# The node stage of a GNN layer with a top-2 mixture of experts: the router's logits out of the second matmul layer, x+h rebuilt from h on ScalarE, a ring of three PSUM banks, smaller last groups, and constants and the first expert's weights fetched in earlier stages

## The chip, the cores and the metric

The kernel runs on one core of one Trainium2 chip. Each core has five engines that run their own instruction streams and meet only at semaphores: PE (TensorE, matmuls, with PEld for the loading of its stationary operand), DVE (VectorE), ACT (ScalarE), POOL (GpSimd, which here issues indirect DMAs) and SP (SyncE, which issues plain DMAs). The metric is the device time of one execution in microseconds (us), median of several runs; lower is better.

## The reference, cut to what matters

6250 nodes with 256 features, 100000 edges with 64 features, 8 experts:

```
x  = x + h + upd                 # h = layernorm(x)
  gate = sigmoid(silu(rbf @ W1 + b1) @ W2 + b2)          # per edge
  aggr = segment_sum(gate * h[src], dst)                 # per node
  upd  = silu(concat([h, aggr]) @ U1 + c1) @ U2 + c2     # per node
f  = layernorm(x)
logits = f @ gate_w + gate_b
probs  = softmax(logits); the two largest of 8 are kept
x  = x + sum over the two chosen experts e of probs[e] * (gelu(f @ W1[e] + b1[e]) @ W2[e] + b2[e])
```

## The kernel before, in words

The program has four stages, one after the other, each closed by a barrier at which all engines meet. **normalise** computes h (stored to DRAM scaled by a constant, as `scaled_h`). **edges** walks 196 blocks of 512 edges and leaves `aggr` in SBUF, transposed. **nodes** walks 49 tiles of 128 nodes in seven groups of seven. **experts** works through the lists that nodes has written, 512 entries a block.

The node stage before, for one group k, uses two halves of buffers in turn. SP loads x and h of the group (L730, L731). PE transposes h twice, one half of its 256 features at a time (`turn`, L834, into `node_pt`), ACT copies the result out (`copy`, L790, into `node_ht`). PE computes layer 1 in two halves of 32 matmuls in all (`layer1`, L848, into `node_pz`), ACT applies silu with the bias (L796, into `node_s`). PE computes layer 2 (L855) into `node_pu`, which holds a whole group in four PSUM banks. DVE has meanwhile built x + h + c2 (`base`, L949 and L951), and adds layer 2 to it for the whole group at once (`update`, L957). It takes mean and variance (L964, L969), finds 1/std by three Newton steps (L971 to L979) and normalises (L983, into `node_f`). PE transposes the normalised rows (`turn` on `node_f`, L834), ACT copies them (`node_ft`), PE computes the logits with 28 matmuls of 8 columns (`logits`, L862), DVE and ACT compute softmax and ranks (L990 to L1022). `places` (PE, L871 to L876) counts how many nodes ahead chose the same expert, `route` (DVE, L1027 to L1035) turns that into slots, and POOL scatters each tile's rows twice into the experts' lists (L767, 14 indirect DMAs a group).

PE's order is written out by hand in `step(k)`: it runs layer 1 and 2 of group k, between them the transposes of group k+1's h and of group k-1's normalised rows, and the logits of group k-1 at the end. DVE's order is likewise by hand: shift(k-1), update(k), router(k-1), norm(k), route(k-1), base(k+1).

At the start of nodes, SP loads six constants (L719 to L724) and POOL makes masks; at its end POOL waits for the last scatters and the barrier follows (L632). The experts stage then makes a table of block counts from the list lengths (DVE, L1263 to L1277), fills the 512 rows behind each list with zeros (`tail`, L1165), loads weights (ACT's queue), splits expert 0's weights into a high and a low part (`split`, L1285 to L1289), loads the first rows (L1170), turns them (PE, L1372), rounds (ACT, L1236), subtracts (DVE, L1307), prepares the bias rows (DVE, L1293 to L1302), and only then starts its first matmul (L1382).

## Time and profile before

| | us |
|---|---|
| median of the runs | 1764.87 (1764.66 to 1769.75) |
| the profiled execution: its time | 1770.62 |
| the profiled execution: span from the first to the last instruction | 1768.9 |
| stage normalise, from the span's start | 0 to 57.2 |
| stage edges | 57.2 to 1060.5 |
| stage nodes | 1060.5 to 1338.65 |
| stage experts | 1338.65 to 1768.9 |

The span is what the trace covers; the profiled execution took 1.7 us more than it. The stages edges and nodes are bounded by their last and first instructions; the 2 us between 1058.4 and 1060.5 are the barrier between them. Times in the rows further down are counted from the span's start. A row of a timeline gives the start and the duration of a run of equal instructions, and in square brackets how long the engine was idle before it and on what it waited. A row of windows gives, for a stretch of the span, each engine's busy time, the clock granted to TensorE (1.00 is 2.4 GHz, 0.50 is 1.2 GHz), the share of the time that the DMA engines were busy, and GB/s.

### The profile page before, as it was taken

The numbers are of one execution on the slowest core, as the hardware profiler recorded it, in microseconds if no ns is written. First come the engines' busy times: TensorE is split into PE (matmuls) and PEld (weight loads), VectorE is DVE, ScalarE is ACT, GpSimd is POOL, SyncE is SP. The second block draws the span as 40 slices with busy tenths as digits, with TensorE's granted clock in tenths as the row PEclk, the third lists the DMA queues.
The fourth block names the chain that finished last, engine by engine and source line by source line (L and its number), as shares of the span: only waits on it lengthen the run. The fifth ranks groups of instructions, "written<-read, shape, count | busy, mean of one in ns | idle before, by whom it ended". The sixth has DMA issues, their size and how long they took to land. (4 is left out here: it accounts for less than half of the span.)

```text
span 1768.9 us, 35785 instructions
## 1 busy us (share of the span) xinstructions
PE 1564.4 (88%) x11530; PEld 1313.2 (74%) x11531; DVE 1301.8 (74%) x2314; ACT 1052.0 (59%) x1411; POOL 1073.8 (61%) x1022
## 2 busy tenths in 40 slices
PE   0699999999999999999999985998721999999896
PEld 0588888888888888888888873666521888888785
DVE  7688888888888888888888871667634666665664
ACT  4788888888888888888888861232200333334332
POOL 4577777777777777777777750064661454544554
PEclk9999999999999999999999997999855999999998
DMA  7666666566566665666665634253323455664554
GB/s 262 191 152 158 156 152 161 153 156 159 152 159 155 152 162 153 156 158 152 159 156 152 164 90 146 84 190 125 119 83 118 99 102 87 125 114 84 99 114 63
DMA packets 124519, 246.30 MB, mean 139 GB/s; under 512 B 21523, under 2 KB 80022, under 8 KB 123704
## 3 DMA queue, kind: packets, MB, share of 16 engines
q0 software_dynamic: 59104, 131.08, 31.2%
q1 hardware_dynamic: 57952, 105.08, 22.4%
q10 hardware_dynamic: 7418, 9.62, 1.8%
q8 instruction: 19, 0.31, 0.1%
q14 instruction: 26, 0.21, 0.0%
HBM read 200.34 MB, written 45.36 MB: 139 GB/s over the span
## 5 line engine op out<-in xcount | busy, mean ns | idle before, releaser
L376 POOL DMA_INDIRECT edge_ghs<-scaled_h,edge_src x784 | 752.1, 959 | 272.2 <-issue 238.6
L577 PE MATMUL edge_p<-edge_w2f,edge_hid 128*128 128x256 f32 x1568 | 355.7, 380 | 0.0
L577 PEld LDWEIGHTS edge_p<-edge_w2f,edge_hid 128*128 128x128 f32 x1568 | 299.7, 191 | 49.2 <-issue 0.3
L1206 POOL DMA_INDIRECT out<-exp_y,exp_index x116 | 193.2, 1666 | 228.1 <-DVE exp_y L1313 194.1
L458 DVE SCALAR_TENSOR_TENSOR edge_p<-edge_p,edge_ghs 128x1024 f32<-128x1024 f32 x196 | 241.6, 1233 | 111.4 <-ACT edge_p L402 111.4
L402 ACT ACTIVATE edge_p<-edge_p 128x1024 f32<-128x1024 f32 x196 | 197.6, 1008 | 170.6 <-PE edge_p L581 100.7
L465 DVE TENSOR_TENSOR edge_mlo<-edge_p,edge_mhi 128x1024 f16<-128x1024 f32 x196 | 238.9, 1219 | 11.3 <-ACT edge_mhi L408 11.1
L579 PE MATMUL edge_p<-edge_w2hi,edge_hhi 128*128 128x256 f32 x784 | 238.4, 304 | 0.0
L580 PE MATMUL edge_p<-edge_w2lo,edge_hhi 128*128 128x256 f32 x784 | 219.1, 279 | 0.0
L581 PE MATMUL edge_p<-edge_w2hi,edge_hlo 128*128 128x256 f32 x784 | 218.9, 279 | 0.0
L408 ACT ACTIVATE edge_mhi<-edge_p 128x1024 f16<-128x1024 f32 x196 | 200.0, 1020 | 3.1 <-DVE aggr L485 3.1
L1242 ACT ACTIVATE exp_g<-exp_p,exp_b1c 128x512 f32<-128x512 f32 x116 | 79.9, 689 | 189.5 <-PE exp_p L1384 189.5
L556 PE MATMUL edge_p<-edge_xs,edge_w1hi 128*128 128x512 f32 x392 | 171.5, 437 | 13.9 <-DVE edge_xs L445 12.4
L579 PEld LDWEIGHTS edge_p<-edge_w2hi,edge_hhi 128*128 128x128 f32 x784 | 147.9, 189 | 11.3
L557 PE MATMUL edge_p<-edge_xs,edge_w1lo 128*128 128x512 f32 x392 | 154.5, 394 | 0.0
L580 PEld LDWEIGHTS edge_p<-edge_w2lo,edge_hhi 128*128 128x128 f32 x784 | 147.8, 189 | 2.5
L581 PEld LDWEIGHTS edge_p<-edge_w2hi,edge_hlo 128*128 128x128 f32 x784 | 147.6, 188 | 0.0
L445 DVE TENSOR_TENSOR edge_xs<-edge_x,edge_xs 64x512 fp32r<-64x512 f32 x196 | 134.8, 688 | 13.7 <-ACT edge_xs L415 7.6
L1396 PE MATMUL exp_p<-exp_w2hi,exp_ghi 128*128 128x256 f32 x464 | 131.8, 284 | 13.9 <-DVE exp_glo L1343 13.9
L767 POOL DMA_INDIRECT lists<-node_f,node_ia x49 | 53.0, 1082 | 146.8 <-DVE node_ib L1035 125.0
L452 DVE TENSOR_TENSOR edge_hlo<-edge_p,edge_hhi 128x1024 fp32r<-128x1024 f32 x98 | 120.0, 1225 | 16.7 <-ACT edge_hhi L397 13.1
L1397 PE MATMUL exp_p<-exp_w2lo,exp_ghi 128*128 128x256 f32 x464 | 130.6, 281 | 0.0
(200 smaller groups left out, 3301.4 us busy)
## 6 DMA issues: line engine op xcount, KB each, us to landing
edge_x<-in_rbf SPq DMA_DIRECT2D x196, 256.0 KB, 4.6
exp_rows<-lists SPq DMA_DIRECT2D x30, 520.0 KB, 4.2
edge_ghs<-scaled_h,edge_src POOLq DMA_INDIRECT x784, 2.9
node_x<-in_x SPq DMA_DIRECT2D x7, 896.0 KB, 5.4
node_h<-scaled_h SPq DMA_DIRECT2D x7, 896.0 KB, 9.8
out<-node_x SPq DMA_DIRECT2D x7, 896.0 KB, 4.3
norm_x<-in_x SPq DMA_DIRECT2D x3, 1536.0 KB, 14.4
scaled_h<-norm_x SPq DMA_DIRECT2D x3, 1536.0 KB, 5.1
```

The lines of the kernel that those rows point to most:

```text
L376: nc.gpsimd.indirect_dma_start(out=ghs[u][:, t, :], out_offset=None, in_=scaled_h, in_offset=bass.IndirectOffsetOnAxis(ap=src[:, column:co ...
L402: nc.scalar.activation(p2[u][:], p2[u][:], ACT.Tanh, scale=0.5).then_inc(tanh_done, 1)
L408: nc.scalar.activation(mhi[u][:], p2[u % 2][:].rearrange("p t d -> p (t d)"), ACT.Copy).then_inc(mhi_done, 1)
L458: nc.vector.scalar_tensor_tensor(out=p2[u % 2][:], in0=p2[u % 2][:], scalar=1.0, in1=ghs[u][:], op0=ALU.add, op1=ALU.mult).then_inc(msg_do ...
L465: nc.vector.tensor_tensor(mlo[u][:], p2[u % 2][:].rearrange("p t d -> p (t d)"), mhi[u][:], ALU.subtract).then_inc(mlo_done, 1)
L556: mm(p1[:, c, :], w1hi[:, cols], xs[u % 2][:], start=True, stop=False)
L557: last = mm(p1[:, c, :], w1lo[:, cols], xs[u % 2][:], start=False, stop=True)
L577: last = mm(out, hid[:, c, edge], w2f[:, c, :], start=False, stop=end)
L579: mm(out, hhi[:, c, edge], w2hi[:, c, :], start=False, stop=False)
L580: mm(out, hhi[:, c, edge], w2lo[:, c, :], start=False, stop=False)
L581: last = mm(out, hlo[:, c, edge], w2hi[:, c, :], start=False, stop=end)
L1206: nc.gpsimd.indirect_dma_start(out=out, out_offset=bass.IndirectOffsetOnAxis(ap=index[:, t:t + 1], axis=0), in_=y[:, t, :], in_offset=None ...
```

## The change

A class `NodeTiles` keeps buffers across the stages, and `FirstExpert` keeps those of expert 0.

- *normalise*: POOL makes the masks there; ACT's queue loads gate_w, c2 by column, U2 and U2 transposed (4 DMAs); PE, with 8 matmuls of 8 columns, and ACT compute U2 @ gate_w, which becomes 8 further columns of U2 (`u2x`, 264 wide), and the sums that the later normalisation needs (`cg`).
- *edges*: SP loads U1, c1, gate_b, c2 and the first two groups of h ahead of its loop; DVE runs `for_nodes` after the first eight blocks (scales U1, splits c2 into bf16 parts, and makes two factors a node); at the end of SP's loop these factors are written to DRAM and read back in another order, in 6272 pieces of 8 bytes.
- *nodes*: eight groups, of 7, 7, 7, 7, 7, 7, 4 and 3 tiles. x is no longer loaded: ACT rebuilds x+h from the stored h with one scale and one shift a node (`base`). The bias c2 goes in by a bf16 matmul. Layer 2 runs tile by tile through a ring of three PSUM banks, and each bank holds 272 columns: the update, its product with gate_w, and h @ gate_w. DVE adds tile by tile; it computes the logits from these columns with ten small operations (`logits`). The transposes of normalised rows, their copies and the logit matmuls go. ACT normalises (`normed`). Expert 0's weights are loaded and split at the start, the table and the tails are made at the end.
- *experts*: no table, tails, weights or split of expert 0; the bias rows come first.

```
-NG = NT // GT
+SIZES = (7, 7, 7, 7, 7, 7, 4, 3)
+NG = len(SIZES)
...
-GH = GN // 2
+RING = 3
...
+            for k in range(DC):
+                for c in range(DC):
+                    nc.tensor.matmul(pgate[:, k * NE:(k + 1) * NE], u2tf[:, c, k * P:(k + 1) * P], kept.gw[:, c, :],
+                                     start=c == 0, stop=c == DC - 1)
...
+            sp.wait_ge(factor_done, 3)
+            sp.dma_start(back.rearrange("(p t) c -> p t c", p=P), factor[:]).then_inc(back_out, 16)
+            sp.wait_ge(back_out, 16)
+            sp.dma_start(kept.back[:], back.rearrange("(t p) c -> p t c", p=P)).then_inc(back_in, 16)
+            sp.wait_ge(back_in, 16)
...
             for g in range(NG):
                 if g + 2 < NG:
-                    load(g + 2, g % 2, False)
-                keep(g)
+                    sp.wait_ge(base_done, g + 1)
+                    sp.wait_ge(turned, DC * (g + 1))
+                    kept.load_h(sp, scaled_h, g + 2)
+                sp.wait_ge(x1_done, FIRST[g] + SIZES[g])
+                sp.dma_start(tiles_of(out, g), x1[g % 2][:, 0:SIZES[g], 0:D]).then_inc(x1_sent[g % 2], 16)
...
+            def base(g):
+
+                act.wait_ge(kept.h_in[g % 2], 16 * (g // 2 + 1))
...
+                for t in range(SIZES[g]):
+                    n = FIRST[g] + t
+                    last = nc.scalar.activation(x1[g % 2][:, t, 0:D], kept.h[g % 2][:, t, :], ACT.Identity,
+                                                bias=kept.back[:, n, 0:1], scale=kept.back[:, n, 1:2])
...
+                for t in range(SIZES[g]):
+                    last = nc.scalar.activation(f[g % 2][:, t, 0:D], x1[g % 2][:, t, 0:D], ACT.Identity,
+                                                bias=shift[g % 2][:, t:t + 1], scale=rstd[g % 2][:, t:t + 1])
+                last.then_inc(f_done, 1)
...
+                    if n >= RING:
+                        pe.wait_ge(x1_done, n - RING + 1)
+                    mm(to[:, 0:UW], kept.ones[:], kept.c2parts[:], start=True, stop=False)
                     for c in range(DC):
-                        last = mm(plogit[:, t, :], ft[:, c, t * P:(t + 1) * P], gw[:, c, :],
-                                  start=c == 0, stop=c == DC - 1)
-                last.then_inc(logit_done, 1)
+                        mm(to[:, ZW:UW], ht[g % 3][:, c, rows], kept.gw[:, c, :], start=False, stop=False)
+                    for c in range(DC):
+                        last = mm(to[:, 0:ZW], s2[g % 2][:, c, rows], kept.u2x[:, c, :], start=False,
+                                  stop=c == DC - 1)
+                    last.then_inc(u2_done, 1)
...
+            for g in range(NG):
+                early = min(3, SIZES[g])
+                if g + 1 < NG:
+                    layer1(g + 1, 0)
+                layer2(g, range(0, early))
+                if g + 2 < NG:
+                    turn(g + 2, 0)
+                if g + 1 < NG:
+                    layer1(g + 1, 1)
+                if g + 2 < NG:
+                    turn(g + 2, 1)
+                if g >= 1:
+                    places(g - 1)
+                layer2(g, range(early, SIZES[g]))
...
+            for g in range(NG):
+                early = min(3, SIZES[g])
+                if g >= 1:
+                    norm(g - 1)
+                    logits(g - 1)
+                    router(g - 1)
+                    behind_rows(g - 1)
+                update(g, range(0, early))
+                if g >= 1:
+                    route(g - 1)
+                update(g, range(early, SIZES[g]))
...
-            split(0)
+            bias_parts()
             take(0)
             x_low(0)
-            bias_parts()
```

On PE, the middle of the node stage, before (a piece of one group: the second half of layer 1, the transposes of the normalised rows `node_f` with layer 2 around them, the transposes of the next h, the first half of the logits; `node_pz`, `node_pu` and `node_pt` are the PSUM tiles of layer 1, layer 2 and the transposes):

```order
L848 MATMUL node_pz<-node_ht,node_u 128x512 x2
L848 MATMUL node_pz<-aggr,node_u 128x512 x2
L848 MATMUL node_pz<-node_ht,node_u 128x384 x2
L848 MATMUL node_pz<-aggr,node_u 128x384 x2
L834 MATMUL node_pt<-node_ident,node_f 128x128 x7
L855 MATMUL node_pu<-node_u,node_s 128x256 x6
L834 MATMUL node_pt<-node_ident,node_f 128x128 x7
L855 MATMUL node_pu<-node_u,node_s 128x256 x8
L834 MATMUL node_pt<-node_ident,node_h 128x128 x7
L862 MATMUL node_pu<-node_gate_w,node_ft 128x8 x14
```

On PE, the same place of the changed program (the last of the three early tiles of layer 2, the first transposes of h two groups ahead, the second half of layer 1 of the next group, the other transposes, and the start of `places`; `kept_c2parts` is the bias, `kept_u2x` the widened U2):

```order
L1014 MATMUL node_pu<-kept_c2parts,kept_ones 128x272
L1016 MATMUL node_pu<-kept_gate_w,node_ht 128x8 x2
L1018 MATMUL node_pu<-kept_u2x,node_s 128x264 x2
L985 MATMUL node_pt<-kept_ident,kept_h 128x128 x7
L1002 MATMUL node_pz<-node_ht,kept_u 128x512 x2
L1002 MATMUL node_pz<-aggr,kept_u 128x512 x2
L1002 MATMUL node_pz<-node_ht,kept_u 128x384 x2
L1002 MATMUL node_pz<-aggr,kept_u 128x384 x2
L985 MATMUL node_pt<-kept_ident,kept_h 128x128 x7
L1028 MATMUL node_pq<-node_chosen,kept_below 128x56
```

What moved: no transpose of `node_f` and no `node_ft` is left, layer 2 of one group is wrapped around layer 1 of the next, and the columns of the logits stand inside each tile of layer 2.

On ACT, one group of nodes in the changed program (from the silu of one half of layer 1 to that of the other):

```order
L937 ACTIVATE node_s<-node_pz,kept_c 128x896
L952 ACT_TABLE_LOAD
L952 ACTIVATE node_prob<-node_logit 128x56
L945 ACTIVATE node_f<-node_x_0,node_shift,node_rstd 128x256 x7
L917 ACTIVATE node_ht<-node_pt 128x896
L928 ACTIVATE node_x_0<-kept_h,kept_back 128x256 x7
L937 ACT_TABLE_LOAD
L937 ACTIVATE node_s<-node_pz,kept_c 128x896
L917 ACTIVATE node_ht<-node_pt 128x896
```

What moved here: 14 instructions of 256 columns (L945 and L928) are new on ACT, the four copies into `node_ft` are gone.

On DVE, the start of the experts stage before:

```order
L1277 CAST exp_table<-exp_packed 128x8
L1285 CAST exp_w1hi<-exp_w1f 128x1024
L1286 CAST exp_w2hi<-exp_w2f 128x1024
L1288 TENSOR_TENSOR exp_w1lo<-exp_w1f,exp_w1hi 128x1024
L1289 TENSOR_TENSOR exp_w2lo<-exp_w2f,exp_w2hi 128x1024
L1318 COPY exp_behind_next<-exp_rows 128x16
L1307 TENSOR_TENSOR exp_xlo<-exp_px,exp_xhi 128x1024
L1293 MEMSET exp_onef 128x128
L1294 CAST exp_one<-exp_onef 128x128
L1298 CAST exp_b2hi<-exp_b2f 1x2048 x2
L1301 CAST exp_b2parts<-exp_b2f 1x2048
L1302 TENSOR_TENSOR exp_b2parts<-exp_b2f,exp_b2hi 1x2048
```

On DVE, the start of the experts stage in the changed program:

```order
L1425 MEMSET exp_onef 128x128
L1426 CAST exp_one<-exp_onef 128x128
L1430 CAST exp_b2hi<-exp_b2f 1x2048 x2
L1433 CAST exp_b2parts<-exp_b2f 1x2048
L1434 TENSOR_TENSOR exp_b2parts<-exp_b2f,exp_b2hi 1x2048
L1450 COPY exp_behind_next<-exp_rows 128x16
L1439 TENSOR_TENSOR exp_xlo<-exp_px,exp_xhi 128x1024
```

What moved: the bias rows stand ahead of the first rows' low part, and neither the table nor the split of expert 0 stands in this stage.

## Rows read from the trace of the kernel before

**Rows 1.** Windows: length; busy (count) PE, PEld, DVE, ACT, POOL; clock; DMA; GB/s.

```profile
57.20:1058.40 1001.20, 993.37 (x8218) 842.43 (x8219) 844.66 (x1077) 818.94 (x1079) 752.11 (x784) 1.00 0.61 153
1060.50:1338.65 278.15, 195.81 (x910) 135.94 (x910) 144.93 (x494) 58.68 (x102) 106.25 (x107) 0.81 0.36 120
```

**Rows 2.** Windows inside nodes and at the start of experts.

```profile
1131.38:1159.59 28.21, 26.78 (x131) 18.43 (x131) 20.50 (x69) 8.93 (x15) 7.77 (x7) 0.94 0.34 116
1338.65:1366.36 27.71, 1.94 (x9) 1.58 (x9) 16.21 (x33) 2.31 (x2) 3.42 (x6) 0.50 0.54 174
```

**Rows 3.** Timeline, PE and ACT in the first group of nodes.

```profile
1074.28 1.73 PE L834 MATMUL node_pt<-node_ident,node_h 128*128 128x128 f32 x7 [14.94 <-DMA node_h<-scaled_h]
1077.13 1.12 PE L834 MATMUL node_pt<-node_ident,node_h 128*128 128x128 f32 x4 [1.13 <-ACT node_ht L790]
...
1088.46 1.16 ACT L796 ACTIVATE node_s<-node_pz,node_c 128x512 f32<-128x512 f32 x2 [8.55 <-PE node_pz L848]
1089.67 1.99 PE L848 MATMUL node_pz<-node_ht,node_u 128*128 128x512 f32 x4 [0.48 <-ACT node_s L796]
...
1094.49 1.45 PE L848 MATMUL node_pz<-aggr,node_u 128*128 128x384 f32 x4
1097.20 6.31 PE L855 MATMUL node_pu<-node_u,node_s 128*128 128x256 f32 x28 [1.25 <-ACT node_s L796]
1103.35 0.93 PE L834 MATMUL node_pt<-node_ident,node_h 128*128 128x128 f32 x7
```

**Rows 4.** Timeline of a middle group.

```profile
1128.08 3.19 PE L862 MATMUL node_pu<-node_gate_w,node_ft 128*128 128x8 f32 x28
...
1132.39 1.28 ACT L796 ACT_TABLE_LOAD   x1
1133.66 2.84 PE L848 MATMUL node_pz<-aggr,node_u 128*128 128x512 f32 x4
```

**Rows 5.** Timeline of DVE, statistics to normalising in the first group.

```profile
1105.67 2.39 DVE L964 BATCH_NORM_STATS2 node_stats<-node_x 128x6 f32<-128x256 f32 x7
...
1111.86 0.41 DVE L983 TENSOR_SCALAR node_f<-node_x,node_mean_var,node_rstd 128x256 f32<-128x256 f32 x1
```

**Rows 6.** Timeline, the last group's logits, slots and scatters.

```profile
1302.75 0.22 DVE L990 TENSOR_TENSOR node_logit<-node_pu,node_gate_b 128x56 f32<-128x56 f32 x1 [10.80 <-PE node_pu L862]
...
1311.22 0.96 POOL L767 DMA_INDIRECT lists<-node_f,node_ia  x1 [0.87 <-DVE node_ib L1035]
1327.66 0.96 POOL L767 DMA_INDIRECT lists<-node_f,node_ib  x1 [0.30 <-issue]
1338.65 0.96 POOL L1189 MEMSET exp_zeros<- 128x1040 f32 x1 [10.03 <-POOLq L632]
```

**Rows 7.** Timeline, DVE, PE and ACT until the experts' first matmul.

```profile
1342.56 0.17 DVE L1277 CAST exp_table<-exp_packed 128x8 int32<-128x8 f32 x1
...
1354.42 1.94 PE L1372 MATMUL exp_px<-exp_ident,exp_rows 128*128 128x128 f32 x8 [45.92 <-DMA exp_rows<-lists]
...
1357.61 1.23 DVE L1307 TENSOR_TENSOR exp_xlo<-exp_px,exp_xhi 128x1024 fp32r<-128x1024 f32 x1 [3.12 <-ACT exp_xhi L1236]
...
1359.15 2.44 DVE L1298 CAST exp_b2hi<-exp_b2f 1x2048 fp32r<-1x2048 f32 x2
...
1362.85 2.28 DVE L1302 TENSOR_TENSOR exp_b2parts<-exp_b2f,exp_b2hi 1x2048 fp32r<-1x2048 f32 x1
...
1366.36 0.79 PE L1382 MATMUL exp_p<-exp_xhi,exp_w1hi 128*128 128x512 f32 x1 [9.99 <-issue]
```

**Rows 8.** DMA view: a queue's packets, MB, share; an issue's KB, us to landing.

```profile
q10 hardware_dynamic: 7418, 9.62, 1.8%
...
node_h<-scaled_h SPq DMA_DIRECT2D x7, 896.0 KB, 9.8
```

**Rows 9.** Timeline of SP, its last load of edges.

```profile
1022.10 0.55 SPq L100 DMA_DIRECT2D edge_x<-in_rbf  x1
```

**Rows 10.** Timeline of normalise: ACT's scaling of h.

```profile
45.73 6.98 ACT L207 ACTIVATE norm_x<-norm_x,norm_shift,norm_rstd 128x256 f32<-128x256 f32 x14
```

More of the change, by code:

```diff
@@ L31 @@
 GT = 7
-NG = NT // GT
+SIZES = (7, 7, 7, 7, 7, 7, 4, 3)
+NG = len(SIZES)
+FIRST = tuple(sum(SIZES[:g]) for g in range(NG))
 GN = GT * P
 PARTS = (7, 12, 12, 12, 6)
-GH = GN // 2
+RING = 3
 NE = 8
+ZW = D + NE
+UW = ZW + NE
 H = 512
@@ L743, in _ @@
+            sp.wait_ge(zero_done, 3)
+            sp.wait_ge(table_done, 1)
+            for e in range(NE):
+                behind = sp.value_load(first_expert.table[0:1, e:e + 1, 1:2].rearrange("o s c -> o (s c)"),
+                                       min_val=0, max_val=NPAD)
+                there = lists[bass.ds(behind + e * LIST, XB), :].rearrange("(t p) d -> p t d", p=P)
+                sp.dma_start(there, zeros[:]).then_inc(tails_out, 16)
             sp.wait_ge(x1_sent[0], 16 * ((NG + 1) // 2))
@@ L783, in _ @@
+            pool.wait_ge(f_sent[1], sent(NG - 1 - NG % 2))
         @block.scalar
         def _(act):
[L785 to L798 removed]
@@ L825, in _ @@
             mm = nc.tensor.matmul
-            pe.wait_ge(consts_in, 16 * NCONST)
-            pe.wait_ge(masks, 5)
-            pe.wait_ge(prep, 1)
-            def turn(n, tiles, c):
-                if not isinstance(n, int) or n > 0:
-                    pe.wait_ge(copied, n)
-                for t in range(GT):
-                    last = nc.tensor.transpose(pt[:, t // 4, (t % 4) * P:(t % 4 + 1) * P],
-                                               tiles[:, t, c * P:(c + 1) * P], ident[:])
-                last.then_inc(turned, 1)
@@ L838, in layer1, with turn @@
-            def layer1(k, u, m):
-                if not isinstance(k, int) or k > 0 or m > 0:
-                    pe.wait_ge(silu_done, k * DC + m)
-                for half_cols, cols in enumerate(cut):
-                    width = cols.stop - cols.start
+            def turn(g, c):
+                pe.wait_ge(kept.h_in[g % 2], 16 * (g // 2 + 1))
+                if g + c > 0:
+                    pe.wait_ge(copied, g * DC + c)
+                for t in range(SIZES[g]):
+                    last = nc.tensor.transpose(ptf[:, t * P:(t + 1) * P], kept.h[g % 2][:, t, c * P:(c + 1) * P],
+                                               kept.ident[:])
+                last.then_inc(turned, 1)
@@ L1053, in _ @@
-            base(0, 0, 32)
-            for k in range(NG + 1):
-                step(k, k % 2, k // 2, 32 * ((k + 1) // 2 + 1))
-def experts(nc, fill, lists, out, w1, b1, w2, b2):
+                nc.vector.tensor_tensor(one, one, pl, ALU.mult)
+                link(nc.vector.tensor_tensor(two, two, pl, ALU.mult))
+                nc.vector.tensor_reduce(slot_f[:, 0, 0:n], one, AX.X, ALU.add)
+                link(nc.vector.tensor_reduce(slot_f[:, 1, 0:n], two, AX.X, ALU.add))
+                nc.vector.tensor_copy(ia[u][:, 0:n], slot_f[:, 0, 0:n])
@@ new lines, in _ @@
+            split_first()
+            for g in range(NG):
+                early = min(3, SIZES[g])
[5 more added lines that the diff above has]
+                update(g, range(0, early))
+                if g >= 1:
+                    route(g - 1)
+                update(g, range(early, SIZES[g]))
+            norm(NG - 1)
+            logits(NG - 1)
+            router(NG - 1)
```

778 lines of the change are left out of this document (412 added, 366 removed).

## The prediction

> **What bounds the kernel now.** I read the windows by stage first, because the change leaves edges and most of experts alone. In edges PE is busy 993.4 of 1001.2 us, DVE 844.7 [rows 1]: PE sets that stage, and DVE has (1001.2 - 844.7) / 196 = 0.80 us to spare in each block. Nodes is the loose stage: PE is busy 195.8 of 278.15 us at a mean clock of 0.81 [rows 1]. The finer windows and the timeline show three parts. (a) Its start: PE waits 14.9 us until h lands and then works cold [rows 3]. (b) Groups of some 28.2 us in which PE is busy 26.8 [rows 2]: PE sets the pace. At each group's border the clock drops for a while; the 28 logit matmuls of 8 columns stand right before it, and four layer-1 instructions of 512 columns then take 2.84 us instead of 1.99 [rows 3, 4]. (c) Its end: the last logits are known at 1302.75, slots follow until 1310.4, fourteen scatters take 1.264 us each (0.96 and 0.30), and after the last of them there are 10.0 us of waiting and draining before the barrier opens [rows 6]. PE is idle through all of this. Experts then spends 27.7 us, of which PE is busy 1.9, before its first matmul [rows 2, 7].
>
> **Normalise and edges.** PE's 8 small matmuls and ACT's two copies come after ACT's last scaling in normalise; some 16 cold instructions at twice 0.114 us [rows 4] are 3.6 us, and the stage waits 4 us there for its stores anyway. I take +0.5 (0 to 1). `for_nodes` puts some 15 instructions on DVE, about 4.6 us at 0.2 to 0.4 us each (the short operations of the router and the normalising row are the nearest [rows 5, 6]); with 0.80 us spare in a block [rows 1], five or six blocks of slack take it up once the buffers allow, and without that cover it costs 4.6. SP's eight extra issues at 0.55 us [rows 9] delay its first loads by 4 us, which it has ahead. I take +4 (0 to 8) for the stage.
>
> The `back` factors are the dangerous part: 6272 pieces of 8 bytes, read after SP's last load at 1022.65 [rows 9] plus some 4 us for the write. No row has such pieces. The nearest is queue q10: 7418 packets in 1.8% of 16 engines' span [rows 8], that is 1768.9 x 0.018 / 7418 = 4.3 ns a packet over all 16 engines, so 27 us; if half of that is payload, 15. The read then ends between 1043 and 1056 and the stage's last instructions stand at 1058 to 1060: hidden. Should the gathers that share the engines stretch it to 43 us, the stage ends some 11 us later. I take 0 (0 to +11). On this the Trainium skill speaks against the change: "DMA: Bandwidth & Descriptors", section "Specifications", gives 512 bytes as the least transfer for full rate, with a read-modify-write below. No row here has such a read. By that page it would be slow for its 50 KB, and it is case C below that it would make.
>
> **Nodes.** PE's work a group in the new order: layer 1 is two halves of 6.05 us (1089.67 to 1095.9, less the last instruction's latency [rows 3]), 12.1; two transposes of h of 0.93 [rows 3], 1.85; layer 2 a tile: four instructions of 264 columns at 6.15/28 x 264/256, about 0.22, four of 8 columns at 0.114 (3.19/28) [rows 3, 4], and one bf16 instruction of 272 columns, not in the trace, between 0.06 (an eighth of a 512-column fp32 one) and 0.23 (as much as a 256-column fp32 one), I take 0.12: together 1.46, and 10.2 for seven; `places` 0.5. Sum 24.7 against 28.2 now. Gone from PE are two transposes of `node_f` (1.9), 28 logit instructions (3.2) and the waits; added are the columns of the logits and the bias (4.0 of the 10.2).
>
> Nobody should hold PE up. DVE loses `base` (two operations of 2.0 us) and the normalising (2.4), and gains ten small ones: about 17 of the 24.7 us. From a group's last update to its choice, which `places` waits for, DVE needs 0.7 for update, 0.4 for the last statistics, 3.8 for 1/std (1105.67 to 1111.86 less 2.39 [rows 5]), 2.4 for the logits, 1.5 for the exponential with its table load [rows 4] and about 5 of the 7.7 us from logits to slots [rows 6]: 13.8, while PE has 18.4 us of other work until `places`. ACT gets 14 instructions of 0.5 us (6.98/14 [rows 10]) for four copies less: some 15.5 us. What is late next is h: its load is issued when the group before has left DVE and took 9.8 us before, behind another load [rows 8]; PE reaches it 10.5 us into the next group. That margin is under 1 us (see the rivals).
>
> The sum of the stage from its start: first turn to layer 2 took 1097.2 - 1074.3 = 22.9 [rows 3]; two more cold turns (1.73 and 1.13 each [rows 3]) 5.7 and one more half of layer 1, 6.05: 34.6, and h and the constants lie ready, so the 13.8 us ahead of the first turn go. The rest of the first step: 10.2 + 1.85 + 6.05 = 18.1, so 52.7. Four steps of 24.7: 151.5. The step beside the 4-tile group, with less layer 1 and fewer transposes: 19.5, so 171. From there the sixth group's slots take about 17 on DVE (13.8, `places`, and the next group's early tiles between), 188. Then POOL has 28 scatters in a row (7 + 4 + 3 tiles, twice), because the small groups' slots come before it is through: 28 x 1.264 + 0.9 = 36.3, so 224, and the 10.0 us of drain [rows 6]: **234**. The tails, 8 x 520 KB issued after the table, land at about 230 and are hidden by the drain. Against 278.2 this is -44. The smaller last groups leave 6 scatters, not 14, behind the last group's slots; what counts is that POOL then never waits for slots, once it has those of the sixth group.
>
> **Experts.** Gone before the first matmul: the table (until 1342.73), the tails before the first rows, split 0 and bias rows on the path. In their place: rows are loaded at once (some 4.5 us with a register load), turn 1.9, rounding 1.0, low part 1.2; beside these the bias rows, 1359.15 to 1365.13 = 6.0 [rows 7], whose input lands after some 6, end at +12, then the low part 1.2 [rows 7]: first matmul at **+13.7** (11 to 16) against 27.7: -14. Six later tails that ran beside the matmuls: 0 to -4; I take 0, since they were hidden.
>
> **Sum**: +0.5 + 4 - 44 - 14 = -53.5. The profiled execution took 1770.6 (span 1768.9 and 1.7 around it): 1717.1. The median of the runs is 5.75 lower than that execution, so 1711.4; I say **1712**.
>
> **Rivals.**
> A. *The group stays at 28 us.* Some other wait or the clock's dips go on: the trace shows a dip at each border [rows 2, 4] and its cause is only inferred from what stands before it. Against it: PE's new order has no place where it must wait. Five groups of 3.5: +17.5, about 1730.
> B. *The ring makes it slower.* PE passes through three banks and waits on DVE's update at each tile; if PE then idles between tiles and its clock stays at 1.2 GHz through layer 2, its 10.2 us a group cost twice as much: +10.2 x 7 = 71, so 1783. It decides from three quarters of layer 2 at the low clock (53.5 of 71). For it: the clock did fall at borders between small pieces [rows 4]. Against it: DVE needs about 0.7 us for a tile and PE 1.46. The Trainium skill has this as a rule: "TensorE: Matmul & The Clock Gate", section "A second HAM failure mode: psum-queue depth-cycling", says that cycling through PSUM banks each iteration leaves short idle times between groups of matmuls, so that the clock swings between its levels. In edges the trace doesn't agree: PE also goes from bank to bank there, at 1.00 [rows 1].
> C. *`back` holds up the end of edges*: +11 at 43 us, about 1722.
> D. *h is late at its turn in each group*: nothing at 9.8 us, about 2.5 us a group at 13, so five times 2.5: 1724.
> E. *Shorter end*: most of the 10.0 us wait is drain of the scatters' queue, and if it shrinks the tails end the stage: 1708; with the tails' gain in experts, 1704.
>
> **Chances.** Main 0.58 (1703 to 1719 by its unknown prices: bf16 bias 0.06 to 0.23 a tile, -3 to +5; edges -4 to +4; prologue -3 to +2); A 0.18; B 0.03; C 0.08; D 0.08; E 0.05. The range 1698 to 1738 leaves out B, and what A, D and E would add to the outer prices. About 0.3% (5 us) is what a measurement of this kernel can tell from no change; all cases but B lie below 1760: faster 0.95, same 0.02 (B at three quarters), slower 0.03.
>
> **What would show it.** After: PE's period in the middle groups 24.7 us, clock 1.00 there; PE's first transpose within 1 us of the stage's start; stage nodes about 234 us long, its end still scatters and then 10 us of POOL's queue; first expert matmul 13.7 us after the stage's start; edges 1001 to 1009 long with SP's read of `back` landed before DVE's last addition. Wrong if `places` or the third tile of layer 2 shows PE idle on DVE, if PE waits for h by more than 1 us a group, or if the windows of the groups show a clock under 0.95.

## The result, and the profile after

The changed kernel takes **1725.51 us** (median, 1723.34 to 1726.54), the kernel before on the same chip 1766.36 (one run more than the 1764.87 of the table ahead of the prediction): a ratio of 0.9762, 95% interval 0.9742 to 0.9782. It is faster by 41 us, inside the forecast range (1698 to 1738), 13.5 us above the forecast of 1712, and above the 1703 to 1719 that the main case alone was given. The profiled execution took 1723.34 us, its span 1721.6. By stage, in us:

| stage | before | after | difference | forecast |
|---|---|---|---|---|
| normalise | 57.2 | 58.5 | +1.3 | +0.5 |
| edges | 1003.3 | 1014.5 | +11.2 | +4 |
| nodes | 278.15 | 233.5 | -44.6 | -44 |
| experts to the first matmul | 27.7 | 14.6 | -13.1 | -14 |
| rest of experts | 402.5 | 400.45 | -2.1 | 0 |

The windows of the kernel after answer to [rows 1, 2]: edges, nodes, then pieces of nodes (two of PE's middle steps, the step beside the 4-tile group, the last scatters, what follows them), and the start of experts. Columns as in [rows 1].

```profile
58.53:1070.60 1012.07, 1002.09 (x8216) 846.38 (x8216) 851.68 (x1091) 821.34 (x1079) 760.80 (x784) 1.00 0.61 154
1073.00:1306.53 233.53, 182.86 (x861) 124.17 (x861) 128.15 (x619) 93.58 (x151) 97.37 (x102) 0.85 0.38 127
1123.56:1147.60 24.04, 24.04 (x124) 16.55 (x123) 16.43 (x78) 13.32 (x21) 2.77 (x3) 1.00 0.28 88
1147.60:1171.70 24.10, 24.10 (x124) 16.56 (x124) 16.57 (x78) 13.32 (x21) 13.85 (x15) 1.00 0.49 155
...
1219.60:1241.00 21.40, 20.21 (x101) 14.01 (x100) 16.64 (x79) 10.36 (x18) 14.42 (x15) 0.92 0.46 155
...
1267.00:1293.30 26.30, 0.40 (x10) 0.25 (x7) 14.59 (x96) 1.80 (x4) 20.21 (x21) 0.50 0.53 183
1293.30:1306.53 13.23, 0.00 (x0) 0.00 (x0) 0.00 (x0) 0.00 (x0) 0.01 (x2) 0.50 0.64 211
1306.53:1321.14 14.61, 1.94 (x9) 1.57 (x9) 9.37 (x9) 2.31 (x2) 2.24 (x3) 0.50 0.34 111
```

In the middle steps PE is busy for all of the 24.1 us at a granted clock of 1.00, where it had 26.78 of 28.21 us at 0.94 [rows 2]. After PE's last tile of layer 2 (it ends at 1265.7) the scatters go on for 27.6 us, with only `places` of the last groups beside them on PE, and then come 13 us in which no engine computes, while the DMA engines are 64% busy.

PE's timeline in one of these steps shows a whole tile of layer 2 (the first three rows, one bank of the ring), the next tile, the transposes with the second half of layer 1, and `places`:

```profile
1129.57 0.28 PE L1014 MATMUL node_pu<-kept_c2parts,kept_ones 128*128 128x272 bf16 x1
1129.69 0.51 PE L1016 MATMUL node_pu<-kept_gate_w,node_ht 128*128 128x8 f32 x4
1130.05 1.14 PE L1018 MATMUL node_pu<-kept_u2x,node_s 128*128 128x264 f32 x4
1131.02 0.28 PE L1014 MATMUL node_pu<-kept_c2parts,kept_ones 128*128 128x272 bf16 x1
...
1133.93 0.93 PE L985 MATMUL node_pt<-kept_ident,kept_h 128*128 128x128 f32 x7
1134.69 1.88 PE L1002 MATMUL node_pz<-node_ht,kept_u 128*128 128x512 f32 x4
...
1141.47 0.19 PE L1028 MATMUL node_pq<-node_chosen,kept_below 128*128 128x56 bf16 x1
```

No row has a wait in brackets. A tile takes 1131.02 - 1129.57 = 1.45 us, and the bias instruction, whose price no row of before had, 0.12 (1129.69 - 1129.57, to the start of the next row; the 0.28 is its own latency). [rows 4] had 3.19 us of logit matmuls at this place.

At the end, POOL's timeline (the last run of scatters starts at 1257.88), and the start of experts on DVE and PE, which answer to [rows 6, 7]:

```profile
1257.88 0.97 POOL L904 DMA_INDIRECT lists<-node_f,node_ia  x1 [3.52 <-DVE node_ib L1187]
...
1292.34 0.97 POOL L904 DMA_INDIRECT lists<-node_f,node_ib  x1 [0.30 <-issue]
1306.53 0.20 POOL L1345 MEMSET exp_ident<- 128x128 f32 x1 [13.22 <-POOLq L784]
...
1313.63 2.44 DVE L1430 CAST exp_b2hi<-exp_b2f 1x2048 fp32r<-1x2048 f32 x2 [4.61 <-DMA exp_b1c<-in_eb]
1313.99 1.94 PE L1502 MATMUL exp_px<-exp_ident,exp_rows 128*128 128x128 f32 x8 [34.80 <-DMA exp_rows<-lists]
...
1319.86 1.23 DVE L1439 TENSOR_TENSOR exp_xlo<-exp_px,exp_xhi 128x1024 fp32r<-128x1024 f32 x1
...
1321.14 0.80 PE L1512 MATMUL exp_p<-exp_xhi,first_w1hi 128*128 128x512 f32 x1 [5.20 <-DVE exp_xlo L1439]
```

The 10.03 us behind the last scatter [rows 6] have become 13.22, and the first matmul waits for the low part (L1439), which stands on DVE behind the bias rows (L1430), which wait for the constant `b1c`.

In the DMA view of the end of edges the write of the factors and the read in 8-byte pieces have a row each (KB, median us to landing):

```profile
back<-edge_factor SPq DMA_DIRECT2D x1, 49.0 KB, 4.6
kept_back<-back SPq DMA_DIRECT2D x1, 49.0 KB, 6.7
```

Issued at 1039.9, the read has landed by 1046.6, 25 us before DVE's last addition to `aggr` at 1072.1.

Edges is where the forecast missed. There PE is still the bound, with no wait in the middle, but it is slower. PE's groups by form there, before and then after (us in total, mean ns); both stretches hold nearly the same instructions:

```profile
L577 PE MATMUL edge_p<-edge_w2f,edge_hid 128*128 128x256 f32 x1440 | 325.6, 380 | 0.0
L580 PE MATMUL edge_p<-edge_w2lo,edge_hhi 128*128 128x256 f32 x721 | 201.5, 279 | 0.0
L556 PE MATMUL edge_p<-edge_xs,edge_w1hi 128*128 128x512 f32 x361 | 156.8, 434 | 0.0
```

```profile
L727 PE MATMUL edge_p<-edge_w2f,first_w1f 128*128 128x256 f32 x1440 | 325.8, 379 | 0.0
L730 PE MATMUL edge_p<-edge_w2lo,edge_hhi 128*128 128x256 f32 x712 | 201.0, 282 | 0.0
L706 PE MATMUL edge_p<-edge_xs,edge_w1hi 128*128 128x512 f32 x356 | 156.2, 439 | 0.0
```

The plain fp32 form (first row of each) costs the same; the forms whose operands are stored as float32r (the others) are 1% longer. These are latencies; from start to start, the 256-column float32r matmuls went from 0.117 to 0.119 us (means over the same stretch). From one instruction to the same one two blocks later it is 10.10 us before and 10.18 after, in the whole middle of the stage. That pace is called "two blocks" below.

### The profile page after: what moved, and what is told of

It reads as the page before. It is cut to its first block and busy times, and to the rows that moved or that the text cites. A ratio compares the mean times of both kernels' runs of the same rounds, so it can differ in the third digit from the quotient of the medians.

```text
span 1721.6 us, 35938 instructions
## 1 busy us (share of the span) xinstructions
PE 1564.1 (91%) x11497; PEld 1309.5 (76%) x11498; DVE 1287.1 (75%) x2430; ACT 1090.0 (63%) x1464; POOL 1078.1 (63%) x1025
## 5 line engine op out<-in xcount | busy, mean ns | idle before, releaser
L500 POOL DMA_INDIRECT edge_ghs<-scaled_h,edge_src x784 | 760.8, 970 | 273.4 <-issue 238.7
L727 PE MATMUL edge_p<-edge_w2f,first_w1f 128*128 128x256 f32 x1568 | 354.8, 379 | 0.0
L727 PEld LDWEIGHTS edge_p<-edge_w2f,first_w1f 128*128 128x128 f32 x1568 | 298.5, 190 | 50.0 <-issue 0.5
L1356 POOL DMA_INDIRECT out<-exp_y,exp_index x116 | 197.0, 1698 | 210.5 <-DVE exp_y L1445 176.5
L514 ACT ACTIVATE first_w1f<-edge_p,edge_b1c 128x512 f32<-128x512 f32 x196 | 124.2, 685 | 2.2 <-PE edge_p L707 1.1
L514 ACT ACTIVATE edge_p<-edge_p,edge_b1c 128x512 f32<-128x512 f32 x196 | 121.4, 658 | 5.8 <-PE edge_p L707 5.8
L738 PE MATMUL edge_pg<-edge_onehot,edge_mhi 128*128 128x64 f16 x1568 | 119.1, 194 | 4.2 <-DVE aggr L609 2.2
```

What stands on the lines that cost most here:

```text
L500: nc.gpsimd.indirect_dma_start(out=ghs[u][:, t, :], out_offset=None, in_=scaled_h, in_offset=bass.IndirectOffsetOnAxis(ap=src[:, column:co ...
L514: last = nc.scalar.activation(rows[:, c, :], p1[:, c, :], ACT.Silu, bias=b1c[:, c:c + 1])
L727: last = mm(out, hid[:, c, edge], w2f[:, c, :], start=False, stop=end)
L1356: nc.gpsimd.indirect_dma_start(out=out, out_offset=bass.IndirectOffsetOnAxis(ap=index[:, t:t + 1], axis=0), in_=y[:, t, :], in_offset=None ...
```

## The experiments

"Edges", "nodes" and "prologue" (experts to the first matmul) are the lengths of these in the profiled execution; in the changed kernel 1014.5, 233.5 and 14.6. They vary by 2 to 3 us between executions of kernels that don't touch them (nodes 230.95 to 233.7), the rest of experts by 7 (400.5 to 407.5). So a difference of 3 us in one length is shown only where a row shows its cause too. Two ratios with intervals of this width differ clearly from some 0.003 on, which is 5 us. Ratios are to the kernel before on the same chip; the changed kernel's is 0.9762.

### What made edges longer

The first theory was a lost phase: `for_nodes` on DVE delays one block by 4.6 us, and the stage then runs with another offset between gathers and matmuls.

**e1_spread**: `for_nodes` in pieces behind six of the first eight blocks.

```
             for k in range(8):
                 step(k, k % 4, k, fills(k - 1), (k + 1) // 2)
-            for_nodes()
+                for_nodes(k)
```

> The changed kernel with for_nodes cut into six pieces of at most 1.1 us, one behind each of six of the unrolled steps of edges instead of one piece of 4.6 us behind the eighth. Theory 'phase': the one piece set the chain of PE, ACT and DVE back by some 3 us against POOL's gathers, and in that position one gather in 8 instead of one in 16 runs beside DVE's one-hot comparison and takes 1.1 instead of 0.95 us; spread, the messages follow their gathers by 5 to 6 us as before the change, the mean gather falls from 0.969 to about 0.958 us, edges falls from 1012.3 to about 1003, the time to about 1716. Rival 'addresses' (edges is slower because its buffers lie elsewhere, hid shared with expert 0's weights): the pace of 10.19 us for two blocks stays, only the one setback of up to 4 us goes, 1721 to 1726.

Measured: 1724.63 (1720.38 to 1726.59), ratio 0.9765 (0.9749 to 0.9782). Edges took 1011.8, so 2.7 came back; two blocks stayed at 10.18. The lag of a block's message behind its gather (from the end of the block's last gather to the start of DVE's multiplication with it, mean) was 8.4 us in the changed kernel and was 5.8 here, as before (5.6). The theory falls for the pace; `for_nodes` costs 2.7 once. The time of the whole can't be told from the changed kernel's; what shows the 2.7 is the stage and PE's wait (under e2). From PE's first matmul of edges to DVE's last addition it is 1009.8 us here and 1009.3 in e11, the other kernel with this edit, against 1012.4 to 1015.4 in the eight that have the new tiles and `for_nodes` in one piece.

**e2_delay**: the kernel *before*, with 4.6 us of idle work on DVE at that place.

```
+            for n in range(11):
+                nc.vector.tensor_scalar(idle[:], idle[:], 1.0, None, ALU.mult).then_inc(idle_done, 1)
+                dve.wait_ge(idle_done, n + 2)
             with dve.Fori(2, NS // 4 - 1) as i:
```

> The kernel before with eleven idle DVE operations of 0.42 us (4.6 us in all, on a tile that nothing else uses) behind the eighth step of edges. Theory 'phase': the gathers' mean rises from 0.958 to about 0.969 us, two blocks take 10.18 instead of 10.10 us, the messages follow their gathers by 8 to 9 us, and the time rises by 8 to 11 us to about 1775. Rival 'addresses': the 4.6 us are taken up or are lost once, +0 to +5 us, pace 10.10.

Measured: 1775.52 (1774.14 to 1777.48), ratio 1.0053 (1.0037 to 1.0070). DVE's last addition stands 5.0 us later, the lag goes from 5.6 to 10.6 and stays there, two blocks stay at 10.10. PE's wait for DVE just behind that place, in the changed kernel and here:

```profile
PE edge_p L706 <- DVE edge_xs L569: 2.6, 1, 2.6
PE edge_p L563 <- DVE edge_xs L447: 3.8, 1, 3.8
```

The kernel before and e1 have no such wait there. So the delay is lost almost whole, because PE waits for DVE, and the pace doesn't hang on it. The time itself rose by 9 us (6.5 to 12.4 by the interval), as much as the phase theory said, and the trace shows only 5.0 of it; the two profiled executions are 3.5 apart. Where the rest lies is open.

The next theory was the place of the tiles in SBUF: the new tiles that are kept across stages moved all of edges' tiles. Bytes within a partition, from the compiled programs:

```
tile         before   changed   e5_pad   e9_oldplace
edge_w1hi     92576    141824   141856         92576
edge_xs0     119168    168416   168448        119168
edge_hhi     127360    173952   174016        127360
edge_hid     123264  (in w1f)  (in w1f)       160192
aggr          16544     65792    65792         16544
```

**e5_pad**: two pads of 32 bytes a partition, which put weights, inputs and hidden parts at the same place within 64 bytes as before.

```
         a = Alloc(nc, ctx, "edge")
+        a.sb("pad0", [P, 8])
...
+        a.sb("pad1", [P, 8])
         hhi = a.sb("hhi", [P, DC, SUP], F32R)
```

> The changed kernel with two unused tiles of 32 bytes a partition, ahead of the edge weights and ahead of hhi, so that the moving tiles of the float32r matmuls of edges (xs, w2hi, w2lo) start at the same place within 64 bytes as before the change. Theory 'addresses, by their last bits': the float32r matmuls go back from 0.119 to 0.1166 us and two blocks of edges from 10.18 to 10.10 us, 7 us off: about 1718. Rival (it is not the last bits but which part of SBUF the tiles lie in, or the shared hid): 10.18 stays, 1725.

Measured: 1730.79 (1727.43 to 1732.56), ratio 0.9780 (0.9751 to 0.9809), two blocks 10.19. The place within 64 bytes is not it.

**e6_ownhid**: the silu's output, which the change put into the first expert's `w1f`, in a tile of edges again.

```
-        hid = first_expert.w1f
+        hid = a.sb("hid", [P, DC, SUP])
```

> The changed kernel with a tile of its own for hid in edges, next to xs as before the change, not expert 0's w1f. Theory 'hid': the pace of two blocks goes back from 10.18 to about 10.10 us, since ACT's writes and PE's reads of hid then lie beside each other again. Rival: the pace stays at 10.18 (the float32r matmuls, which do not read hid, are the slower ones).

Measured, in one run: 1729.38. Two blocks stay at 10.18 in its trace, so it is not `hid`.

**e9_oldplace**: the operands of the float32r matmuls and `aggr` at the addresses of before, and with them the other tiles of the class `EdgeTiles` (indices, inputs, plain weights). The lines shown are edges' part of the edit; the rest of it gives `FirstExpert` and the tiles of nodes their places around these.

```
-        xs = [a.sb(f"xs{i}", [P, SUP], F32R) for i in range(2)]
-        hid = first_expert.w1f
+        xs = [first_expert.w2hi[:, 2 * i:2 * i + 2, :].rearrange("p c d -> p (c d)") for i in range(2)]
+        hid = a.sb("hid", [P, DC, SUP])
...
-        hhi = a.sb("hhi", [P, DC, SUP], F32R)
-        hlo = a.sb("hlo", [P, DC, SUP], F32R)
+        hhi, hlo = first_expert.w1hi, first_expert.w1lo
```

> The changed kernel, with every tile that edges' float32r matmuls read (the four weight parts, the two input tiles, the two hidden parts) and the accumulator put back to the very SBUF addresses that they have in the kernel before; the new tiles of nodes and of the first expert lie around them. Instructions and their order are those of the changed kernel. Theory (the float32r matmuls' 2% come from where their tiles lie in SBUF): in the middle of edges two blocks take 10.10 us again, the 256-column float32r matmuls are issued 0.1166 us apart (0.1191 in the changed kernel), and the time falls by 7 to 8 us from the changed kernel's, ratio to before about 0.972. Rival (the pace comes from something else in the program: the tiles that DVE and the gathers use, or the code's place): two blocks stay at 10.18, the time within 2 us of the changed kernel's, ratio about 0.977.

Measured: 1716.87 (1715.13 to 1718.42), ratio 0.9705 (0.9684 to 0.9727). Two blocks take 10.10, edges 1007.4, 7.1 less. Its groups by form, against the two fences above:

```profile
L728 PE MATMUL edge_p<-edge_w2f,edge_hid 128*128 128x256 f32 x1440 | 326.4, 380 | 0.0
L731 PE MATMUL edge_p<-edge_w2lo,first_w1hi 128*128 128x256 f32 x720 | 200.9, 279 | 0.0
L707 PE MATMUL edge_p<-first_w2hi,edge_w1hi 128*128 128x512 f32 x360 | 156.3, 434 | 0.0
```

The float32r forms are back at 279 and 434 ns. On the same chip e10, with the changed kernel's addresses, has two blocks at 10.18. The placement makes this part of the loss. Which tile does, and why, stays open. POOL's gathers change along with the pace and not with the lag: their mean is 0.959 us before and 0.960 here, with one in 16 over 1.05 us, and 0.970 in the changed kernel and in e1, with one in 8. PE never waits for them in the middle of the stage; whether they slow PE's matmuls or are slowed with them is not shown.

### What sets the end of nodes, and the start of experts

**e3_spwait**: the last wait for the scatters' landing on SP, not on POOL.

```
-            pool.wait_ge(f_sent[0], sent(NG - 1 - (NG - 1) % 2))
-            pool.wait_ge(f_sent[1], sent(NG - 1 - NG % 2))
...
             sp.wait_ge(tails_out, 16 * NE)
+            sp.wait_ge(f_sent[0], sent(NG - 1 - (NG - 1) % 2))
+            sp.wait_ge(f_sent[1], sent(NG - 1 - NG % 2))
```

> The changed kernel with the wait for the last scatters at the end of nodes on SP instead of POOL. Theory: the stage's end is POOL's 8 us of draining, which begins only when the last scatters have landed, 4.7 us after their issue because 4 MB of tails share the DMA engines; on SP the drain begins right after the last issue, so the stage ends with the tails, 4 us earlier: about 1721.5. Rival: draining itself waits for the landed scatters, or the tails' landing ends the stage anyway: 0 to -1, 1725.

Measured: 1721.34 (1720.23 to 1725.15), ratio 0.9746 (0.9728 to 0.9764). POOL's row after the last scatter:

```profile
1303.74 0.20 POOL L1345 MEMSET exp_ident<- 128x128 f32 x1 [9.81 <-POOLq L784]
```

13.22 became 9.81. The instructions of POOL's and SP's queues say what these are made of (count, duration in ns as least/median/most, first and last start). DRAIN empties POOL's queue; the rows are of the kernel before, the changed kernel and e3, and the last one is SP's wait for the tails in e3:

```profile
L632 POOLq DRAIN  x1: 8052/8052/8052, 1330.4 to 1330.4; - x1
L784 POOLq DRAIN  x1: 8052/8052/8052, 1298.2 to 1298.2; - x1
L784 POOLq DRAIN  x1: 18619/18619/18619, 1284.4 to 1284.4; - x1
L889 SPq EVENT_SEMAPHORE  x1: 5259/5259/5259, 1298.0 to 1298.0; - x1
```

In the changed kernel the last scatter ends at 1293.3, POOL waits for its landing until 1298.0 (4.7 us, before the change 1.5), and only then the emptying takes its 8.05 us. In e3 the emptying is issued ahead of the last scatters and ends at 1303.05, 9.1 us after them; the last tail lands at 1303.2, SP has waited 5.3 us for it, and then the barrier opens. So the stage now ends with the tails, as the theory said, and with POOL's emptying close behind that limit: the 9.81 are not a wait of POOL alone. The row is 12.5 to 14.2 in the nine kernels with the tails and the wait on POOL, and 9.8 to 10.2 in the three with it on SP (e3, e11, e12). Nodes took 230.3, which by itself lies within the variation.

**e4_sizes7**: seven groups of seven tiles.

```
-SIZES = (7, 7, 7, 7, 7, 7, 4, 3)
+SIZES = (7, 7, 7, 7, 7, 7, 7)
```

> The changed kernel with seven groups of seven (the small last groups undone). Theory: the last slots are known 6 to 8 us later than POOL is ready, and 14 scatters instead of 6 stand behind them: nodes grows from 233.5 to about 241, the time to about 1733. Rival: the end is set by POOL's row of scatters and the drain alone, in whatever groups: within 2 us of 1725.5.

Measured: 1734.51 (1732.88 to 1736.37), ratio 0.9819 (0.9803 to 0.9835); nodes 238.7, where 241 were expected, so the smaller last groups are worth 5.2 us there. By the ratios the whole is 10 us longer; 4.1 of that lie in the rest of experts, within its variation.

**e10_b1first**: the constant ahead of the second expert's weights.

```
+            act.dma_start(b1c[:], b1).then_inc(consts_in, 16)
             weights(1)
-            act.dma_start(b1c[:], b1).then_inc(consts_in, 16)
```

> The changed kernel, with the experts' small constant (b1 in columns) issued ahead of the second expert's 2 MB of weights on ACT's queue and not behind them. Theory (the first expert matmul waits for the bias rows, and these for that constant, whose transfer shares the engines with the weights): the constant lands some 3 us earlier, the turn and the low part follow, the first matmul stands about 2 us earlier than the 14.6 us after the stage's start: total -2. Rival (the turn of the gathered rows, which does not read the constant, sets the first matmul): 0.

Measured: 1721.75 (1721.46 to 1726.96), ratio 0.9741 (0.9717 to 0.9765); prologue 10.9, 3.7 less, where 2 were expected. (The weights that the constant stood behind are 512 KB and 512 KB, 1 MB and not the 2 of the expectation.) The bias rows now start 2.5 us after the stage's start and no longer hold up the low part, which follows the turn:

```profile
1306.12 0.20 POOL L1345 MEMSET exp_ident<- 128x128 f32 x1 [13.40 <-POOLq L784]
...
1308.63 2.44 DVE L1430 CAST exp_b2hi<-exp_b2f 1x2048 fp32r<-1x2048 f32 x2
...
1312.55 1.94 PE L1502 MATMUL exp_px<-exp_ident,exp_rows 128*128 128x128 f32 x8 [34.20 <-DMA exp_rows<-lists]
...
1315.71 1.23 DVE L1439 TENSOR_TENSOR exp_xlo<-exp_px,exp_xhi 128x1024 fp32r<-128x1024 f32 x1 [0.88 <-ACT exp_xhi L1384]
```

### What holds PE at its pace in nodes

**e7_ring2**: two PSUM banks, not three.

```
-RING = 3
+RING = 2
```

> The changed kernel with two PSUM banks in the ring instead of three. Theory: the third early tile of each group must wait until DVE has been through the router of the group before, some 6 to 7 us; the period of a group grows from 24.1 to about 31 us and the time to about 1765. If PE's idle time within layer 2 also drops the clock to 1.2 GHz for the tiles behind it, 3 to 7 us a group more, up to 1800. Rival: two banks are enough since DVE needs only 0.6 us a tile: 1725.

Measured, in one run: 1772.8; nodes 279.1, 45.6 more, so all of the stage's gain is gone. PE's timeline where the third tile of a group comes to a ring of two:

```profile
1131.65 1.14 PE L1018 MATMUL node_pu<-kept_u2x,node_s 128*128 128x264 f32 x4
1138.33 0.41 PE L1014 MATMUL node_pu<-kept_c2parts,kept_ones 128*128 128x272 bf16 x1 [5.54 <-DVE node_x L1084]
...
1139.24 2.11 PE L1018 MATMUL node_pu<-kept_u2x,node_s 128*128 128x264 f32 x4
1141.14 1.70 PE L985 MATMUL node_pt<-kept_ident,kept_h 128*128 128x128 f32 x7
1142.63 3.15 PE L1002 MATMUL node_pz<-node_ht,kept_u 128*128 128x512 f32 x4
1145.62 1.88 PE L1002 MATMUL node_pz<-aggr,kept_u 128*128 128x512 f32 x4
```

PE waits 5.54 us for DVE's addition (L1084, which stands behind the router of the group before), and what follows runs at nearly half speed (2.11 for 1.14, 1.70 for 0.93, 3.15 for 1.88) for 7 us until the clock is back. In five windows of 30 us of this run, from 1080 to 1230, the granted clock is 0.83 to 0.92; the highest and the lowest:

```profile
1110.00:1140.00 30.00, 24.46 (x110) 16.65 (x109) 15.32 (x70) 12.14 (x20) 0.00 (x0) 0.92 0.20 62
1200.00:1230.00 30.00, 26.52 (x120) 18.22 (x121) 14.34 (x73) 10.38 (x16) 11.28 (x13) 0.83 0.30 97
```

**e8_normdve**: the normalising by DVE, as before the change.

```
-                    normed(g - 1)
...
+                for t in range(n):
+                    last = nc.vector.tensor_scalar(f[u][:, t, 0:D], x1[u][:, t, 0:D], mv[:, t, 0:1],
+                                                   rstd[u][:, t:t + 1], ALU.subtract, ALU.mult)
```

> The changed kernel with the normalising of f on DVE (seven operations of about 0.35 us a group) instead of ACT. Theory: PE sets the pace of the groups and DVE has the time, so the period stays 24.1 us; behind the last layer 2, where DVE's chain is the path, 2 to 3 us are lost: about 1728. Rival: DVE's chain is nearly as long as PE's work ahead of places, and the period grows by 2 us a group: 1737.

Measured: 1735.39 (1731.10 to 1735.98), ratio 0.9802 (0.9772 to 0.9831); nodes 238.4, 4.9 more, where 2 to 3 were expected. The middle steps kept 24.07 us. PE's waits for the choice, all of them in the last groups, went from 15.2 to 26.8 us (changed kernel, then e8: us in total, times, longest):

```profile
PE node_pq L1028 <- DVE node_chosen L1154: 15.2, 3, 11.8
PE node_pq L1017 <- DVE node_chosen L1149: 26.8, 4, 14.8
```

The move to ACT pays only where PE has run out of other work.

### The parts together

**e11_best**: the edits of e1, e3 and e10 in one kernel.

> The changed kernel with three edits together: the preparation on DVE spread over six blocks of edges (-1 to -3 by its own run), the last wait for the scatters on SP and not behind POOL's drain (-4.2 by its own run), and the experts' constant ahead of the weights (0 to -2). If the three places lie one behind the other on the path that sets the end, their gains add: -5 to -9 from the changed kernel, ratio to before 0.972 to 0.9735. Rival (the earlier end of nodes only starts the experts' rows while the tails are still landing, so that the gain is given back there): -3 or less.

Measured: 1717.99 (1715.85 to 1719.12), ratio 0.9711 (0.9693 to 0.9729): 0.0051 of 1769.6, 9.0 us, below the changed kernel. Edges 1011.7, nodes 227.75, prologue 10.9: each stage keeps its gain, and the whole agrees with their sum (2.7, 3.4 and 3.7 by the three runs) within the 5 us that ratios can tell.

**e12_best_oldplace**: e11 with the addresses of e9.

> The three edits of e11_best and the old SBUF addresses of e9_oldplace in one kernel. Theory (the four lie at different places of the path that sets the end, and the pace of edges' float32r matmuls hangs on the addresses alone): two blocks take 10.10 us, edges is about 7 us shorter than in e11_best, the rest stays, so the time is 6 to 8 us below e11_best's: ratio to before 0.967 to 0.968. Rival (with the old addresses the spread preparation or the experts' start lose what they gained, since the first expert's tiles lie in the accumulator's neighbourhood and are written while nodes runs): within 3 us of e11_best, ratio 0.9695 or more.

Measured: **1707.73** (1705.37 to 1714.26), ratio 0.9659 (0.9637 to 0.9682), 0.0103 of 1767.6 or 18 us below the changed kernel: the best version. Edges took 1006.4, 5.3 less than in e11, where 7 were expected. Two blocks take 10.13, not 10.10, though the tiles lie as in e9:

```profile
L743 PE MATMUL edge_p<-edge_w2lo,first_w1hi 128*128 128x256 f32 x720 | 201.6, 280 | 0.0
L719 PE MATMUL edge_p<-first_w2hi,edge_w1hi 128*128 128x512 f32 x360 | 157.0, 436 | 0.0
```

280 and 436 ns lie between the two levels. So with the same addresses as e9 more than half of the loss comes back and not all of it; the lag, which differs (9.4 in e9, 5.7 here), may be the rest, but the kernel before and e2 have lags of 5.6 and 10.6 and both run at 10.10. That stays open.

## Why the prediction was right, and where its sizes were off

**The number.** The mechanism of the main case came as forecast in nodes and experts, but the measured 1725.5 lies outside the 1703 to 1719 that this case was given. It lies in the stated range because that was widened for rivals A, C and D, none of which came. So that the range held is in part luck; what carried the time there is worked out below: one step of arithmetic (7.9 us) and a term for edges that was missing (7.1).

**Nodes, right at each mark until the last.** Counted from PE's first transpose at 1073.05, forecast in brackets: first layer 2 at 32.8 (34.6), end of the first step 50.5 (52.7), of four more 146.6 (151.5), of the step beside the 4-tile group 168.0 (171), start of the last run of scatters 184.8 (188), its end 220.3 (224), experts at 233.5 (234). The period was 24.1 for 24.7: the transposes follow each other in 0.76 us (1134.69 - 1133.93), and I had summed their duration of 0.93 with its latency, which is 0.33 of the 0.6 for the two; `places` makes 0.14 more (0.36 for 0.5). That the sum came out within 0.5 us hides two errors: 3.7 us less until the last scatter, 3.2 more behind it. That drain was mis-sized at "the 10.0 us of drain", taken from a kernel in which nothing else was being moved then; now 4 MB of tails fill the DMA engines until about 1301, and POOL waits 4.7 us, not 1.5, for its scatters' landing before the 8.05 us of emptying. e3 took 3.4 us of it away. That the tails delay the landing is read from the DMA share, not tried. Two of the signs of being wrong that I named showed in the last steps alone: PE waits at `places` (15.2 us in three waits from 1250 on), and the clock is 0.92 in the step beside the 4-tile group. There the path ran through DVE's choices and POOL's scatters, as forecast, and not through PE.

**Rivals.** A didn't come: 1.00 in the middle steps. B didn't come with three banks; with two (e7) its mechanism did, with PE waiting 5.5 us at a tile and the clock falling after it. So it isn't the going from bank to bank that costs the clock but the waiting. The Trainium skill's section that I weighed for B ("TensorE: Matmul & The Clock Gate", "A second HAM failure mode: psum-queue depth-cycling") puts the clock's swings down to PE idling between groups of matmuls in a kernel that cycles through banks; e7 agrees in so far as PE idled at a bank and the clock fell, and the changed kernel, which also cycles through its banks each tile, has no idle time there and stayed at 1.00. C didn't come: 6272 pieces took 6.7 us, 1.07 ns each over all engines, where I had 4.3 from q10 [rows 8], whose packets carry some 1300 bytes each and not 8. Even so 49 KB in 6.7 us is slow beside a load of h (896 KB in 7.3); it was short enough to be hidden. D didn't come: the loads of h landed in 7.3 us (median of four), not 9.8, and PE never waited for them. E didn't come: the emptying was most of the 10.0 us, as it said, but it took 8.05 us again, and the wait for the landing ahead of it grew.

**Edges, +4 forecast and +11.2 measured: the missing term.** Two steps failed here. The first is "five or six blocks of slack take it up once the buffers allow". DVE's 0.80 us of slack a block is real, but PE sets the pace and has none: what PE lost while it waited for DVE (2.6 us in the changed kernel, 3.8 in e2) nobody gives back. e2 shows it in the kernel before (4.6 us inserted, 5.0 us lost); in the changed kernel it is 2.7 (e1). That alone did not make the miss, since the +4 had room for it. The second made it: the larger part, 7.1 by e9, had no term at all. I took edges' matmuls as untouched, since the diff leaves them alone, while the new long-lived tiles moved their operands; some 97 pairs of blocks at 0.08 us more each are 8 us. The 1.4 of the 11.2 that are left lie within what the length varies by.

**Experts, +14.6 for +13.7.** The order came as forecast (bias rows, then the low part), with `b1c` 1 us later than the 6 that I took, since it stood behind 1 MB of weights; e10 shows that the first matmul waited for this constant and not for the turn. The later tails I had left at 0 "since they were hidden"; the rest of experts fell by 2.1, less than the 7 that it varies by, so no run tells what they were worth.

**Normalise, +1.3 for +0.5.** PE's 16 small matmuls ran from 54.17 to 57.73, 3.6 us as forecast, but the stage's stores did not cover all of it as I said.

**From the profiled execution to the median.** I subtracted 5.75 us, because before's profiled execution lay so far above its median. After's lies 2.2 below its own. That step alone is 7.9 of the 13.5 us; the sum's -53.5 against -47.3 is another 6.2, and 0.6 goes back for rounding up to 1712. An offset of one execution says nothing on another kernel's: the forecast would better have been a ratio of sums to the median.

## What to carry to other kernels

Slack on a helper engine takes up a one-time delay only if the engine that sets the pace doesn't wait meanwhile; spread such preparation over several iterations or put it where the pacing engine is idle. A change that keeps new buffers alive across a stage moves that stage's tiles: compare the pace of untouched loops before and after by the mean of each form of instruction, and try the old placement. At the end of a stage, look for waits that stand one behind the other on one queue (landing, then emptying), look what the barrier waits for once they are side by side (here the tails), and look for a small constant that is issued behind large weights on the path to the next stage's first instruction.

## What the hardware did that was not expected

- With the same instructions in the same order, the 256-column float32r matmuls of edges are issued 2% further apart (0.117 to 0.119 us) with their tiles 45 to 48 KB higher in SBUF, while fp32 matmuls beside them keep 0.216; the old addresses bring 0.117 back (e9), or half of the difference (e12, 0.118).
- A read of 6272 pieces of 8 bytes landed in 6.7 us, beside the gathers.
- The emptying of POOL's queue (DRAIN) at the end of nodes took 8.05 us in each of the eleven kernels in which POOL first waited for its scatters to land, the kernel before and e2 among them; issued ahead of the last scatters it ended 9.0 to 9.1 us after the last one (e3, e11, e12).
